# A graph layer's table stage: the order of ScalarE's exponentials and flags, of VectorE's first decode, and the width of the self-loop sums

### What does this kernel compute?

```python
x = x + gnn(layernorm(x), edge_index, edge_weight, W, a1, a2)   # 6250 nodes x 256, 106250 edges
x = x + ffn(layernorm(x)[None], ...)[0]
# inside gnn
support = x @ W
r_D = sigmoid(support @ a2)
gated = r_D * support
msg = gated[col] * edge_values[:, None]
out = segment_sum(msg, row, n)
sumnorm = segment_sum(edge_values * r_D[col, 0], row, n)
out = out / sumnorm[:, None]
```

### What does the change do?

- `SCALED` says at which turn of which group ScalarE scales which part of a chunk of blocks. The scalings of chunks 0 to 2 move to other turns, most of them later, and those that share a turn with an exponential stand behind it.
- GpSimd scales odd blocks only below block 26 (before: below 38), so ScalarE scales all of chunk 2.
- ScalarE's flag scaling of group 1 (`weigh(1, 1)`) is issued before that group, and its second guess of the scales (`guess1(1)`) after transposition 14 instead of 16.
- VectorE computes the second part's scales after the lookup of group 1, not before `later(1)`.
- VectorE's first decode of the list of sources, with its waits for the stored table, stands before the marks of group 5, not after them.
- Each of the 54 self-loop products reads its 49 columns twice and so writes 98 columns. Only the first 49 are used.

```diff
@@ -70,7 +70,7 @@
 NPAIR = -(-NB // 2)
 CUTS = (0, 7, 13, 19, NPAIR)
 NCH = len(CUTS) - 1
-SCALED = {(1, 2): (0, 0, 2), (1, 3): (0, 1, 2), (1, 5): (1, 0, 1), (2, 1): (2, 0, 2), (2, 2): (2, 1, 2),
+SCALED = {(1, 2): (0, 0, 2), (1, 4): (0, 1, 2), (1, 5): (1, 0, 2), (2, 0): (1, 1, 2), (2, 4): (2, 0, 2), (2, 5): (2, 1, 2),
           (3, 0): (3, 0, 3), (3, 1): (3, 1, 3), (3, 2): (3, 2, 3)}
 OPENED = ((1, 0), (1, 3), (2, 3))
 assert FIRST + PER >= NPAIR
@@ -567,7 +567,7 @@
             return sum(b // 2 >= c for c in CUTS) - 1
 
         def lent_pool(b):
-            return b % 2 == 1 and b < 2 * CUTS[NCH - 1]
+            return b % 2 == 1 and b < 2 * CUTS[2]
 
         def scaler(b):
             k = int(lent_pool(b))
@@ -807,7 +807,6 @@
             scaled(0)
             scaled(1)
             send(1)
-            scaled(2)
             send(2)
             send(3)
 
@@ -1143,7 +1142,6 @@
             step(measure(at + 14, NB))
             spread(1)
             closed(0)
-            scales(1)
             later(1)
             step(v.tensor_copy(part[:, 0:1], iota[:, 0:1]))
 
@@ -1169,12 +1167,11 @@
             for g in range(1, NG):
                 tiles = share(g, SLAG) if g >= G1 else [()] * 4
                 if g == G1 + 1:
-                    for j in range(NCH):
-                        dve.wait_ge(*stored(j))
-                    decode1(0, CH * KA, 0)
                     v.tensor_copy(iota2, iota[:, 0:NX])
                     step(v.tensor_copy(tri2, tri))
                 lookup(g)
+                if g == 1:
+                    scales(1)
                 pair(g, 0)
                 if g + 1 < NG:
                     flag(g + 1)
@@ -1197,6 +1194,10 @@
                 pair(g, 4)
                 hot(g, 1)
                 pair(g, 5)
+                if g == G1:
+                    for j in range(NCH):
+                        dve.wait_ge(*stored(j))
+                    decode1(0, CH * KA, 0)
                 if g + 1 < NG:
                     mark(g + 1)
                 if g == G1 + 1:
@@ -1636,8 +1637,9 @@
                     guess1(0)
                 if n == 12:
                     weight(0)
-                if n == 16:
+                if n == 14:
                     guess1(1)
+            weigh(1, 1)
             for g in range(1, G1 + 1):
                 pair(g, 0)
                 if g > 1:
@@ -1645,7 +1647,7 @@
                 pair(g, 1)
                 front(g + 1)
                 for i in range(2, PER):
-                    if i == 3:
+                    if i == 3 and g > 1:
                         weigh(g, 1)
                     pair(g, i)
             for g in range(G1 + 1, NG):
@@ -2043,7 +2045,8 @@
             def own_sums(i):
                 pe.wait_ge(s_ownh, i + 1)
                 for t in range(i * TL, (i + 1) * TL):
-                    m = mm(bank[5][:, 0:NB], ownlo[:, t, :], ownhi[:, t, :], t == 0, t == ST - 1)
+                    m = mm(bank[5][:, 0:2 * NB], ownlo[:, t, :], ownhi[:, t, :].unsqueeze(1).broadcast_to([P, 2, NB]),
+                           t == 0, t == ST - 1)
                 if i == NS - 1:
                     m.then_inc(s_owns, 1)
 
```

### What did one profiled run look like?

The page is one execution under the profiler, slowest core; times in us unless marked ns, Lnnn a source line. Parts: engine busy times, 40 slices in busy tenths (PEclk is TensorE's granted clock), DMA queues, the critical chain, the costliest instruction groups (busy, mean ns, idle before and its releaser), DMA issues.

```text
span 1380.2 us, 22825 instructions
## 1 busy us (share of the span) xinstructions
PE 1192.1 (86%) x6533; PEld 957.7 (69%) x6533; DVE 1028.3 (75%) x2618; ACT 567.9 (41%) x2056; POOL 862.3 (62%) x884
## 2 busy tenths in 40 slices
PE   3966788789888889789999998989899899988998
PEld 2966777788787788566766665766566666656887
DVE  8787998989998987718787777777777777765222
ACT  3354455544555444003444444343443434443232
POOL 0173677777777677766777777777777777760000
PEclk9897899899999999759999999999999999999999
DMA  8032455755555455635544446544444444441122
GB/s 271 15 97 96 73 142 151 157 152 149 142 145 142 136 144 146 123 98 113 133 129 120 129 129 119 134 120 127 121 127 123 124 127 122 127 108 36 38 76 72
DMA packets 163712, 166.74 MB, mean 121 GB/s; under 512 B 84709, under 2 KB 136185, under 8 KB 163596
## 3 DMA queue, kind: packets, MB, share of 16 engines
q0 software_dynamic: 39712, 108.02, 30.3%
q1 hardware_dynamic: 102716, 37.97, 11.6%
q10 hardware_dynamic: 21168, 19.35, 4.6%
HBM read 137.12 MB, written 28.14 MB: 120 GB/s over the span
## 4 chain that ended last, share of the span: by engine, by line
PE 47%; DVE 14%; issue 10%; DMA 10%; ACT 9%; POOL 8%; POOLq 1%; SPq 0%; DVEq 0%; ACTq 0%
PE bank L1775 45%; POOL rows L884 8%; DMA rows<-gated_rows_dram,ring_i 7%; ACT big L1551 5%; DVE S L1339 2%; ACT big L1717 2%; DMA overflow_sums_dram<-ovr 1%; PE bank L2020 1%; DVE big L1019 1%; DVE big L973 1%; DVE big L989 1%; DVE big L980 1%; DVE lg L1368 1%; POOL rows L803 1%; DVE hm L1363 1%
## 5 line engine op out<-in xcount | busy, mean ns | idle before, releaser
L1775 PE MATMUL bank<-rows,S 128*128 128x257 f32 (+1 forms) x2254 | 579.1, 391 | 49.8 <-DMA rows<-gated_rows_dram,ring_i 37.2
L884 POOL DMA_INDIRECT rows<-gated_rows_dram,ring_i x516 | 504.5, 978 | 170.0 <-issue 140.4
L1775 PEld LDWEIGHTS bank<-rows,S 128*128 128x128 f32 x2254 | 412.0, 193 | 168.0 <-DMA rows<-gated_rows_dram,ring_i 72.9
L788 POOL DMA_INDIRECT rows<-gated_rows_dram,lg x294 | 286.5, 974 | 105.8 <-issue 75.5
L1775 PE MATMUL bank<-big 128*104 128x128 f32 (+3 forms) x1824 | 237.8, 296 | 74.2 <-ACT big L1551 47.3
L1775 PEld LDWEIGHTS bank<-big 128*104 128x104 f32 (+2 forms) x1824 | 232.8, 201 | 83.6 <-issue 81.5
L1551 ACT ACTIVATE big<-big 128x52 f32<-128x52 bf16 x768 | 180.1, 325 | 13.9 <-ACT ovr L1608 12.7
L1339 DVE TENSOR_SCALAR S<-iota,lof,srec 128x128 f32<-128x128 f32 x588 | 164.8, 368 | 1.8
L1775 PE MATMUL bank<-xn,lg 128*128 128x256 f32 x392 | 100.4, 380 | 0.0
L1775 PE MATMUL bank<-Wxs,xT 128*128 128x512 f32 x196 | 99.9, 634 | 0.3 <-ACT xT L1704 0.3
L1608 ACT COPY ovr<-bank 128x257 f32<-128x257 f32 x98 | 36.2, 370 | 153.2 <-PE bank L1775 132.6
(11 more groups left out here) (271 smaller groups left out, 1522.1 us busy)
## 6 DMA issues: line engine op xcount, KB each, us to landing
overflow_sums_dram<-ovr ACTq DMA_DIRECT2D x98, 128.5 KB, 2.6
rows<-gated_rows_dram,ring_i POOLq DMA_INDIRECT x516, 3.0
gated_rows_dram<-rows SPq DMA_DIRECT2D x49, 128.5 KB, 3.1
ovr<-overflow_sums_dram SPq DMA_DIRECT2D x49, 128.5 KB, 2.8
rows<-gated_rows_dram SPq DMA_DIRECT2D x49, 128.5 KB
out_dram<-S SPq DMA_DIRECT2D x48, 128.0 KB, 1.7
rows<-gated_rows_dram,lg POOLq DMA_INDIRECT x294, 3.0
res<-in_x_dram SPq DMA_DIRECT2D x1, 4352.0 KB
```

The lines of the kernel that those rows point to most:

```text
L788: pool.indirect_dma_start(rows[:, turn(n), :], None, gtab[:, :], bass.IndirectOffsetOnAxis(ap=ring1[:, n:n + 1], axis=0)).then_inc(s_row[t ...
L884: pool.indirect_dma_start(rows[:, slot(b, u), :], None, gtab[:, :], bass.IndirectOffsetOnAxis(ap=ring_i[:, b // CH % 2, n:n + 1], axis=0)) ...
L1775: return nc.tensor.matmul(o, l, r, start=start, stop=stop, skip_group_check=True)
```

### How fast was the old version?

| what | value |
|---|---|
| time, median of 3 runs | 1378.12 us (1367.46 to 1380.12) |
| the profiled execution's own time | 1382.0 us |
| span of the profiled execution | 1380.2 us |
| TensorE busy | 1192.1 us (86%) |
| VectorE busy | 1028.3 us (75%) |
| GpSimd busy | 862.3 us (62%) |
| ScalarE busy | 567.9 us (41%) |
| mean granted TensorE clock | 0.947 |

### What did the forecast say?

VectorE was taken to set the pace in the table stage and GpSimd's gathers in the main loop. Minus 8 us for the table and minus 4 us for the self-loop products led to 1366 us, range 1355 to 1376 us.

### Faster or slower?

Change in run time: -0.67%.

The kernel takes 1366.34 us in the median of 20 runs (1360.13 to 1372.99), the kernel before 1373.6 us in 20 runs (1367.46 to 1381.58). The two medians lie 7.3 us apart. The ratio on record is 0.9933, 95% interval 0.9915 to 0.9951, which is 9.2 us of 1373.6 us (6.7 to 11.7 by the interval). The recorded ratios are not the quotients of the medians, here or in the experiments, so both are given. The profiled execution of after took 1368.91 us and its span is 1367.1 us. That of before took 1382.0 us, 8.4 us above the median of its 20 runs, so the 13.1 us between the two spans are more than the change brings; the two traces have to be compared stage by stage.

A forecast was written before the change was run, and what follows sets the result against it.

The forecast's parts named there:

- VectorE's wait of 8.6 us for the third exponential: Table stage: with flags and exponential ahead of the scalings, the exponential comes near 104.8 us, not 112.79 us: 8 us less.
- The handover of GpSimd's six blocks of chunk 2 to ScalarE: Table stage: GpSimd's six odd blocks go to ScalarE, which had room there, at no cost.
- The shorter waits ahead: Table stage: waits at 86.85 us and for the guess shrink, but VectorE still waits at 99 us; counted as nothing.
- The self-loop sums with their operand twice: Main loop: doubled products cost no time; about 6 us off if the clock returns, at two chances in three minus 4 us.
- The sum of 12 us: Whole kernel: minus 8 us in the table stage and minus 4 us at the self-loop products, for 1366 us.
- The table's term: Table stage: minus 8 us, all from the gate scores' exponential coming earlier.
- the term of the self-loop sums: Main loop: minus 4 us, if the clock returns inside the doubled products, behind which gathers wait 6.07 us.
- The way to a slower kernel: Clock stays low, doubled columns lengthen three groups, later scalings delay table stores and gathers: 1383 us; slower 0.05.

### Why was the prediction right, and which of its steps were not?

The main cause of the measured gain is a pair of edits that only work together: ScalarE's third exponential stands ahead of the scalings of chunk 2, and GpSimd's half of that chunk goes to ScalarE. The order alone made the kernel slower (1379.98 us against 1374.32 us, ratio 1.0030), the handover alone made it slower (1380.31 us against 1371.98 us, 1.0031), and both together made it faster (1363.72 us against 1371.98 us, 0.9935), as much as the whole change (0.9933). VectorE's first selection of table rows, which stands ahead of the stretch where the executions scatter most, says the same: 151.1 us before, 155.2 us with the order alone, 153.1 us with the handover alone, 143.4 us with both. The rest of the change shows no gain of its own that the timings resolve.

- *VectorE's wait of 8.6 us for the third exponential would go, worth 8 us: right.* The exponential was forecast near 104.8 us and ran at 105.14 us, the gate that VectorE makes from it moved from 113.02 to 105.36 us, and the whole table part, with the self-loop sums left as they were, took 7.6 us off by the ratio (0.9945, 0.9917 to 0.9972) and 8.3 us by the medians. One reading was short: between ScalarE's wait of 6.43 us and the flags stood three scalings (107.38 to 109.15 us), not one.
- *The handover of GpSimd's six blocks of chunk 2 to ScalarE would be a side matter at no cost: this step failed.* It is a condition of the gain. GpSimd's scaling of a block takes 1.21 us while VectorE waits, took 1.22 us beside a VectorE product with one input in PSUM, and 2.87 to 4.53 us beside VectorE's products of two tensors that are both in SBUF. Before, the very wait that the new order removes had left GpSimd free to run. With the order changed and the handover left out, GpSimd's last block of the chunk ended at 126.4 us, not 114.7 us, ScalarE stood 15.32 us for the stored chunk, VectorE then waited 8.0 and 3.8 us for what comes behind, and the kernel was 5.7 us slower in the median. The Trainium skill states it so in "SBUF — State Buffer", section "Who interferes with whom": a VectorE instruction with two inputs in SBUF contends with a GpSimd instruction that reads SBUF; the port pair that they share is an exclusive lock, and the order of issue decides who blocks. The trace agrees that the two exclude each other: the scaling that began at 111.83 us ended at 116.36 us, 0.9 us after VectorE's three products of 112.55 to 115.43 us. Who came first it does not show here: GpSimd's record begins at 111.83 us, that of the VectorE product ahead of those three at 111.84 us.
- *Nor was the handover free:* ScalarE's fifteen scalings in a row put an output copy at 114.00 us, and VectorE waited 1.04 us, up to 116.40 us, for the rank sums that TensorE makes behind it.
- *The shorter waits ahead (2.25 us, and 3.7 us for the guess of the scales) would bring nothing, since VectorE meets the wait for the rank sums at 99 us anyway: right as far as the times go.* That wait grew from 2.17 to 7.04 us and took back what had been won; VectorE's own moves alone gave a ratio of 1.0000 (0.9977 to 1.0023). In a second trace of the same table stage, that of the table part alone, the gate came at 102.94 us, so some 2 us may be kept in single executions.
- *The self-loop sums with their operand twice would cost nothing and bring 4 us, as two chances in three of 6 us: the mechanism was seen, the size in the timings not settled.* TensorE's granted clock from 570 to 640 us was 0.68 before and 0.90 after; the third group took 7.76 us at a granted clock of 0.50 (1.2 GHz) before and 4.16 us at 1.00 (2.4 GHz) after, and the gather behind it waited 1.48 us, not 6.07 us. The second group took 5.79 us, not 4.65 us; the three together took 16.68 us, not 20.17 us. From the main loop's first gather to that one, the six traces with single operands took 57.7 us in the mean and the two with double operands 54.0 us, 3.7 us less. Timed alone, the doubled sums took 1373.77 us against 1374.32 us, ratio 0.9983 (0.9961 to 1.0005), which leaves room for 4 us and for nothing. In one of the six traces with single operands the third group ran at the full level too (4.12 us, and a wait of 3.15 us behind it), so the double operand is not the only thing that decides the level, and on average it may bring less than the 3.7 us.
- *The sum of 12 us was too large, and the forecast time was met all the same.* It was counted from 1378.12 us, the median of three runs; 20 runs of the kernel before have 1373.6 us. From there 7.3 us came off by the medians, 9.2 us (6.7 to 11.7) by the ratio. By the medians a start that was 4.5 us too high made up for a gain that was 4.7 us too large, so that 1366.34 us lies 0.3 us from the forecast is luck. The table's term was met (8 us forecast, 7.6 to 8.3 us timed); what is missing lies, as far as the times tell, in the term of the self-loop sums (4 us forecast, 0.5 to 2.3 us timed).
- *The way to a slower kernel, a clock that stays low under longer groups and late stores of the table, did not come:* the clock rose, and the last store of the table was issued at 121.0 us, 3.5 us earlier than before.

### What carries over to other kernels?

An idle stretch of one engine may be what another engine runs in: before removing VectorE's wait, look at what GpSimd does during it and how long the same instruction takes beside the VectorE instructions that will run there instead. An in-order engine's short instruction that others wait for (here an exponential of 0.2 us) belongs ahead of its bulk work that waits for a transfer, but test the order together with the share of the bulk work, since each alone may lose. And where single executions scatter by more than the gain, split the traces at marks that the change cannot touch.

### What did the runs show of the hardware that was not expected?

GpSimd's slow-down reaches its gathers too. Around the self-loop flags of the kernel before, one gather took 0.95 us beside VectorE's selections and 3.27 us beside a product of two tensors of 2.55 us. Timeline of GpSimd and VectorE before:

```profile
565.48 3.17 DVE L1339 TENSOR_SCALAR S<-iota,lof,srec 128x128 f32<-128x128 f32 x12
...
567.59 0.95 POOL L884 DMA_INDIRECT rows<-gated_rows_dram,ring_i  x1 [0.31 <-issue]
...
571.60 2.55 DVE L1421 TENSOR_TENSOR big<-iota,big 128x2304 f32<-128x2304 f32 x1
571.69 3.27 POOL L884 DMA_INDIRECT rows<-gated_rows_dram,ring_i  x1 [0.30 <-issue]
```

The start of the next gather confirms it: 3.57 us later, where 1.25 us is the rule in the same stretch. Two more of these flags (at 576.93 and 582.27 us) met gathers of 3.28 us.

The second surprise is the scatter: the stretch from VectorE's first selection to the first gather of the main loop, which no kernel here changes, took 411.2 to 420.8 us in eight profiles. It goes with TensorE's granted clock: in that stretch the clock was 0.92 in the two traces that took 419.8 and 420.8 us (the handover alone and VectorE's moves alone), and 0.93 to 0.95 in the six that took 411.2 to 415.2 us. VectorE's waits there for the rank sums of TensorE were 34.4 and 37.9 us in those two traces and 23.5 to 31.0 us in the six. Whole executions show the same: in each of the nine sets that have a clock for every execution, 138 executions in all, the longer ones tend to have the lower mean clock (correlation -0.63 to -0.96), by about 9 us for 0.01. What moves the clock from one execution to the next is not shown by any run here and stays open.
